# Two loads of the prologue exchanged between engines, the last steps reordered, and the turning of the attention outputs moved ahead of a later slot's keys and values

## The edit

- Middle: in steps 6 to 28 TensorE turns the outputs of slot g-1 right behind the output projection, ahead of the keys and values of slot g+3, and ScalarE copies in that order. VectorE's order is unchanged there.
- Step 29 turns nothing; slot 28 is turned in step 30, behind the scores. In step 29 VectorE makes the low half of the queries before the division.
- The last slot's second head is split by ScalarE and VectorE instead of GpSimd. The rest of the last output projection runs in another order, and the transposed down scales move from step 25 behind it, their copy from VectorE to ScalarE.
- Prologue: VectorE makes the low half of Wk's first chunk, GpSimd that of Wq's first; Wk's last chunk is split wholly by GpSimd, in step -1; the clip loads are issued by ScalarE; the first layernorm's statistics are taken in halves and some of its steps come a step later; the bias transposes come ahead, the output bias later.
- Down projection: the first four tiles are rounded one by one, VectorE takes tiles 0, 4 and 5, and GpSimd adds six of the eight residuals instead of five.

```diff
-POOL_SUMS = 2 * CH - 3
+POOL_SUMS = 2 * CH - 2
-BY_VECTOR = (0, 2)
-WARM = (8, 12)
+BY_VECTOR = (0, 4, 5)
+TILED = 4
+WARM = (13, 11)
...
@@ steps of the prologue @@
-        STATS_STEPS = {-1: 1, 5: 2, 11: 3}
-        LN1_STEPS = {0: (1, 0), 1: (1, 1), 7: (2, 0), 8: (2, 1), 13: (3, 0), 14: (3, 1)}
+        STATS_STEPS = {-1: (1, 0), 0: (1, 1), 7: (2, 0), 8: (2, 1), 11: (3, 0), 12: (3, 1)}
+        LN1_STEPS = {1: (1, 0), 2: (1, 1), 9: (2, 0), 10: (2, 1), 13: (3, 0), 14: (3, 1)}
...
@@ gpsimd @@
             first_rstd(0)
-            wk_low(0)
+            pool.wait_ge(ln_done, 1)
+            first_query_low()
             weight_split("Wk", 1, 1, wk_lo)
             weight_split("Wv", 1, 2, wv_pool)
             weight_split("Wk", 2, 3, wk_lo)
-            pool.dma_start(clips[:, 0:1], clip_x.rearrange("(a n) -> a n", a=1)).then_inc(clip_in, 16)
-            pool.dma_start(clips[:, 1:2], clip_down.rearrange("(a n) -> a n", a=1)).then_inc(clip_in, 16)
...
                 if live(g + 1):
-                    for hd in range(2):
+                    for hd in range(1 if g + 1 == NSLOT - 1 else 2):
                         split(g + 1, hd)
...
-                if g == 1:
-                    wk_low(3)
+                if g == -1:
+                    weight_split("Wk", 3, 4, wk_lo)
...
@@ scalar @@
+            def last_high():
+                n, hd = NSLOT - 1, 1
+                act.wait_ge(exp_done[hd], n + 1)
+                act.wait_ge(pT_in[n % 2][hd], n_turned(n - 2))
+                nc.scalar.activation(prob16[:, n % 2, hd, 0, :, 0:SK], prob[:, n % 2, hd], ACT.Copy).then_inc(last_split_hi, 1)
...
                 if live(g + 1):
                     exps(g + 1, 1)
+                if live(g - 1) and OUT_LAG <= g < NSLOT - 3:
+                    transposed_outputs(g - 1)
                 if live(g + 3):
                     keys_values(g + 3)
-                if live(g - 1):
+                if live(g - 1) and not OUT_LAG <= g < NSLOT - 3:
                     transposed_outputs(g - 1)
+                if g == NSLOT - 2:
+                    last_high()
...
@@ vector @@
             first_stats(0, TP)
...
             aux(0)
             first_normalise()
+            weight_low("Wk", 0, wk_first_lo)
             weight_low("Wv", 0, wv_lo)
             aux(1, banks[3])
...
             aux(2, banks[4])
-            weight_low("Wq", 0, wq_lo)
...
                 if live(g + 2):
                     keys_values(g + 2)
+                if g == NSLOT - 3:
+                    queries(g + 2)
                 if live(g - 1):
                     divide(g - 1)
                 if live(g - 2) and g != NSLOT - 1:
                     transposed_outputs(g - 2)
-                if live(g + 2):
+                if live(g + 2) and g != NSLOT - 3:
                     queries(g + 2)
...
+                if g == NSLOT - 2:
+                    last_low()
...
@@ tensor @@
-            def last_out_slot(i):
+            def last_out(half, i):
...
-                for t in range(TP):
+                for t in (2 * half, 2 * half + 1):
...
                 if live(g + 1):
                     scores(g + 1)
+                if g == NSLOT - 2:
+                    transposed_outputs(g - 2)
                 if live(g + 2):
                     queries(g + 2)
+                if g == -2:
+                    output_bias()
                 if live(g - 1):
                     weighted_values(g - 1)
                 for m in outs(g):
                     out_projection(m)
+                if live(g - 1) and OUT_LAG <= g < NSLOT - 3:
+                    transposed_outputs(g - 1)
                 if live(g + 3):
                     keys_values(g + 3)
                 if g == NSLOT:
-                    last_out_slot(0)
-                if live(g - 1):
+                    last_out(0, 0)
+                    last_out(0, 1)
+                if live(g - 1) and not OUT_LAG <= g <= NSLOT - 3:
                     transposed_outputs(g - 1)
-                transposed_weight(g)
 
             for g in STEPS:
                 step(g)
-            for i in range(1, HALF):
-                last_out_slot(i)
+            for half, i in ((0, 2), (1, 0), (1, 1), (0, 3), (1, 2), (1, 3)):
+                last_out(half, i)
+            down_scales()
...
```

More of the change, by code:

```diff
@@ L184, in build @@
         ident_done, consts_done, swap_done = sem("ident_done"), sem("consts_done"), sem("swap_done")
-        wk_scaled, w_hi, wq_lo, wk_lo, wv_lo, wo_hi, wo_lo = (
-            sem("wk_scaled"), sem("w_hi"), sem("wq_lo"), sem("wk_lo"), sem("wv_lo"), sem("wo_hi"), sem("wo_lo"))
+        wq_scaled, w_hi, wq_lo, wk_lo, wv_lo, wo_hi, wo_lo = (
+            sem("wq_scaled"), sem("w_hi"), sem("wq_lo"), sem("wk_lo"), sem("wv_lo"), sem("wo_hi"), sem("wo_lo"))
+        wk_first_lo, wq_first_lo = sem("wk_first_lo"), sem("wq_first_lo")
         pool_hi, pool_scaled, wv_pool = sem("pool_hi"), sem("pool_scaled"), sem("wv_pool")
@@ L208, in build @@
         split_lo = [sem("split_lo0"), sem("split_lo1")]
+        last_split_hi, last_split_lo = sem("last_split_hi"), sem("last_split_lo")
         pT_in = [[sem(f"pT_in{ring}{hd}") for hd in range(2)] for ring in range(2)]
@@ L224, in build @@
         xqT_in = [sem(f"xqT_in{c}") for c in range(2, CH)]
-        hv_done, h_first = sem("hv_done"), sem("h_first")
+        hv_done = sem("hv_done")
         down_done, y_done, res_done, res_late = sem("down_done"), sem("y_done"), sem("res_done"), sem("res_late")
@@ L281, in build @@
         WT_STEPS = {26: (0,), 28: (1,), 30: (2,), 31: (3,)}
-        WDS_STEP = 25
         CTX_STEPS = {0: 1, 5: 2, 12: 3}
         C_STEPS = {2: 1, 10: 2, 17: 3}
[L285 to L289, removed]
+        XHI_STEPS = {2: (1, 0), 3: (1, 1), 10: (2, 0), 11: (2, 1), 14: (3, 0), 15: (3, 1)}
+        XLO_STEPS = {3: (1, 0), 4: (1, 1), 11: (2, 0), 12: (2, 1), 15: (3, 0), 16: (3, 1)}
+        W_STEPS = {-5: (("Wk", 0), ("Wv", 0), ("Wq", 0)), -4: (("Wq", 1),), -1: (("Wv", 2),), 0: (("Wq", 2),),
+                   1: (("Wv", 3),), 2: (("Wq", 3),)}
+        LOW_STEPS = {-2: ("Wq", 1), 0: ("Wv", 2), 1: ("Wq", 2), 2: ("Wv", 3), 3: ("Wq", 3)}
         WO_STEPS = {3: 0, 6: 1}
@@ L389, in turn_probabilities @@
             def turn_probabilities(n, hd):
-                sp.wait_ge(split_lo[hd], n + 1)
+                if n == NSLOT - 1 and hd == 1:
+                    sp.wait_ge(last_split_lo, 1)
+                else:
+                    sp.wait_ge(split_lo[hd], n + 1)
                 if n >= 2:
@@ L520, in add_bias, with first_query_low @@
                                         ALU.add).then_inc(xb_done, 1)
[L522 to L530, removed]
+            def first_query_low():
+                cols = slice(0, WC)
+                pool.wait_ge(w_hi, hi_count("Wq", 0))
+                nc.gpsimd.tensor_scalar(Wstage["Wq"][:, :, cols], Wstage["Wq"][:, :, cols], WSCALE, 0.0,
+                                        ALU.mult, ALU.add).then_inc(wq_scaled, 1)
+                pool.wait_ge(wq_scaled, 1)
+                nc.gpsimd.tensor_tensor(W16["Wq"][1][:, :, cols], Wstage["Wq"][:, :, cols], W16["Wq"][0][:, :, cols],
+                                        ALU.subtract).then_inc(wq_first_lo, 1)
             def weight_split(name, c, nth, done):
@@ L569, in step @@
                 if live(g + 1):
-                    for hd in range(2):
+                    for hd in range(1 if g + 1 == NSLOT - 1 else 2):
                         split(g + 1, hd)
-                if (g - 1) in STATS_STEPS:
-                    first_rstd(STATS_STEPS[g - 1])
-                if g == 1:
-                    wk_low(3)
+                if g == -1:
+                    weight_split("Wk", 3, 4, wk_lo)
+                if STATS_STEPS.get(g - 1, (0, 0))[1]:
+                    first_rstd(STATS_STEPS[g - 1][0])
                 if g in LN1_STEPS:
@@ L607, in _ @@
                 nc.gpsimd.tensor_tensor(rstd[:, 2 * i:2 * i + 2], veps[:, 2 * i:2 * i + 2], minus_half[:, 0:2], ALU.pow).then_inc(pool_rstd, 1)
-            pool.wait_ge(xq_done, 2)
+            pool.wait_ge(xq_done, 3)
             for g in range(3, CH + 1):
@@ L632, in _ @@
             act.dma_start(bo_row[:, :], bo.rearrange("(a n) -> a n", a=1)).then_inc(bo_in, 16)
+            act.dma_start(clips[:, 0:1], clip_x.rearrange("(a n) -> a n", a=1)).then_inc(clip_in, 16)
+            act.dma_start(clips[:, 1:2], clip_down.rearrange("(a n) -> a n", a=1)).then_inc(clip_in, 16)
             def aux(what, bank=T_bank):
@@ L657, in _ @@
                 aux(what, banks[2 + what])
+            weights_hi(min(W_STEPS) + 1)
             def exps(n, hd):
@@ L751, in _ @@
             nc.scalar.activation(clip_exp[:, :], clips[:, :], ACT.Silu)
+            act.wait_ge(wds_psum, 1)
+            nc.scalar.activation(wd_scale_all[:, :], O_bank[:, 0:DM], ACT.Copy).then_inc(wds_done, 1)
             def round_x(g):
@@ L785, in _ @@
             act.wait_ge(scale_done, 2)
```

(80 more changed lines are left out.)

## What the kernel has to compute

```python
# x (8, 256, 256), ctx (8, 120, 256); 16 heads of 64; FFN width 704
x = x + xattn(layernorm(x), ctx, ctx)      # causal mask, softmax, output projection with bias
x = x + ffn(layernorm(x))

def ffn(x):
    xq = act_fake_quant(x, clip_x)         # scale from the largest |x| of the whole tensor, 8 bits
    h = silu(xq @ wq(w_gate).T) * (xq @ wq(w_up).T)
    return act_fake_quant(h, clip_down) @ wq(w_down).T   # scale from the largest |h| of all
```

## Where the time went without the edit

| | |
|---|---|
| median of 3 executions | 280.44 us (279.36 to 280.71) |
| the profiled execution | 280.0 us, its span 277.8 us |
| TensorE busy | 254.5 us, 92% |
| VectorE busy | 231.3 us, 83% |
| ScalarE busy | 190.9 us, 69% |
| GpSimd busy | 206.1 us, 74% |
| chain that ended last, by engine | PE 55%, DVE 21%, POOL 10%, DMA 5%, ACT 4%, issue 3% |

### One profiled run, no edit

One profiled execution on the slowest core, in us unless ns is written; L12 is line 12 of the kernel. 1 busy time (PEld: TensorE's weight loads), 2 busy tenths in 40 slices (PEclk: granted clock), 3 DMA queues, 4 the chain that ended last, 5 costly groups with the idle time before them and its releaser, 6 DMA issues.

```text
span 277.8 us, 8003 instructions
## 1 busy us (share of the span) xinstructions
PE 254.5 (92%) x3058; PEld 190.1 (68%) x3060; DVE 231.3 (83%) x462; ACT 190.9 (69%) x513; POOL 206.1 (74%) x253
## 2 busy tenths in 40 slices
PE   4986989889999999999999999999998978998792
PEld 4754766667888778888877888887777833443481
DVE  4857799888987899888899899788895776899896
ACT  2457799849778768886867776888882306995580
POOL 5886999977987879999896588987659026666091
PEclk9999799999999999999999999999999999999999
DMA  7974556998687994989786847548697100300035
GB/s 218 345 229 81 113 125 138 140 232 100 155 165 148 147 188 87 155 166 128 116 116 60 116 95 79 78 92 151 97 159 107 28 2 18 58 1 2 0 113 189
DMA packets 95491, 32.90 MB, mean 118 GB/s; under 512 B 84613, under 2 KB 95198, under 8 KB 95454
## 3 DMA queue, kind: packets, MB, share of 16 engines
q1 hardware_dynamic: 95340, 32.39, 62.8%
q10 hardware_dynamic: 50, 0.01, 0.0%
q0 software_dynamic: 64, 0.00, 0.0%
HBM read 9.45 MB, written 2.10 MB: 42 GB/s over the span
## 4 chain that ended last, share of the span: by engine, by line
PE 55%; DVE 21%; POOL 10%; DMA 5%; ACT 4%; issue 3%; ACTq 1%; SPq 0%; POOLq 0%; DVEq 0%
PE high L1134 24%; PE low L1134 10%; PE pv L1134 6%; PE low L1198 5%; DVE peaks L1081 4%; POOL prob L564 4%; PE low L1251 4%; DMA probT<-prob 3%; POOL prob L561 3%; DVE h L1087 2%; DVE y L1101 2%; PE low L1186 2%; DVE hq L1051 2%; DMA ctx_sb<-in_ctx 2%; ACT prob L668 1%
## 5 line engine op out<-in xcount | busy, mean ns | idle before, releaser
L564 POOL TENSOR_TENSOR prob<-prob 128x480 f16<-128x480 f32 x64 | 70.9, 1107 | 5.3
L668 ACT ACTIVATE prob<-low,exp_bias 128x120 f32<-128x120 f32 x256 | 71.2, 361 | 2.2 <-ACT exp_bias L662 0.2
L561 POOL TENSOR_SCALAR prob<-prob 128x480 f16<-128x480 f32 x64 | 40.4, 631 | 24.5 <-ACT prob L668 23.8
L857 DVE TENSOR_REDUCE low<-low 128x4 f32<-128x480 f32 x64 | 39.1, 657 | 13.5 <-PE low L1198 13.4
L1134 PE MATMUL high<-xT,Wq_hi 128*128 128x512 f16 x128 | 38.4, 382 | 0.3 <-DVE Wq_lo L831 0.3
L1134 PE MATMUL pv<-v_hi,probT 120*128 120x65 f16 x512 | 29.0, 193 | 2.0 <-DMA probT<-prob 1.7
L1134 PEld LDWEIGHTS pv<-v_hi,probT 120*128 120x128 f16 x512 | 26.7, 97 | 6.0 <-DMA probT<-prob 1.9
L1134 PE MATMUL low<-Wo_hi,oT_hi 128*128 128x256 f16 x108 | 29.5, 273 | 0.0
L1134 PE MATMUL low<-Wo_hi,oT_lo 128*128 128x256 f16 x108 | 29.4, 272 | 0.0
L1134 PE MATMUL low<-Wo_lo,oT_hi 128*128 128x256 f16 x108 | 29.4, 272 | 0.0
L683 ACT ACTIVATE k_hi<-high,bk_sb 128x240 f16<-128x240 f32 x32 | 14.8, 463 | 21.1 <-PE high L1134 21.0
(11 more groups left out here) (199 smaller groups left out, 735.2 us busy)
## 6 DMA issues: line engine op xcount, KB each, us to landing
x_sb<-in_x SPq DMA_DIRECT2D x4, 512.0 KB, 3.7
out<-y SPq DMA_DIRECT2D x8, 256.0 KB, 2.1
Wk_stage<-in_L_xattn_Wk SPq DMA_DIRECT2D x4, 256.0 KB, 5.9
Wv_stage<-in_L_xattn_Wv SPq DMA_DIRECT2D x4, 256.0 KB, 6.1
Wq_stage<-in_L_xattn_Wq SPq DMA_DIRECT2D x4, 256.0 KB, 6.5
Wo_f<-in_L_xattn_Wo SPq DMA_DIRECT2D x1, 1024.0 KB, 9.6
probT<-prob SPq DMA_TRANSPOSE x64, 3.2
ctx_sb<-in_ctx SPq DMA_DIRECT2D x4, 240.0 KB, 3.8
```

What stands on the lines that cost most here:

```text
L561: nc.gpsimd.tensor_scalar(prob16[:, ring, hd, 0, :, 0:SK], prob[:, ring, hd], 1.0, 0.0, ALU.mult, ALU.add).then_inc(split_hi[hd], 1)
L564: nc.gpsimd.tensor_tensor(prob16[:, ring, hd, 1, :, 0:SK], prob[:, ring, hd], prob16[:, ring, hd, 0, :, 0:SK], ALU.subtract).then_inc(spli ...
L668: last = nc.scalar.activation(prob[:, ring, hd, u], S_bank[hd][:, u * SK:(u + 1) * SK], ACT.Exp, bias=exp_bias[:, ring, hd, u:u + 1], scal ...
L857: nc.vector.tensor_reduce(S_bank[hd][:, 4 * SK:4 * SK + 4], S_bank[hd][:, 0:4 * SK].rearrange("p (u k) -> p u k", u=4), X, ALU.max).then_i ...
```

## Measured

New time over old: 1.0664, so slower.

| | before | after |
|---|---|---|
| median | 279.9 us (279.35 to 280.71) | 298.63 us (298.05 to 298.86) |
| ratio | | 1.0664, 95% interval 1.0626 to 1.0701 |
| profiled execution, its span | 280.0 us, 277.8 us | 298.85 us, 296.7 us |
| TensorE busy | 254.5 us, 92% | 260.5 us, 88% |
| VectorE busy | 231.3 us, 83% | 228.8 us, 77% |

A forecast was written before the change was run, and what follows sets the result against it. The prediction took TensorE, busy without a gap, to set the pace in the middle. From 280.4 us it added 12.5 us for 23 steps and took off 6.0 us of gains at both ends: 286.9, predicted as 287 us, range 280 to 292.

The forecast's parts named there:

- the prologue: Start of the kernel: Wq_lo leaves VectorE's chain, Wk's last low half leaves GpSimd's, clip loads go; gain estimated at 2.5 us.
- the middle: Steps 6 to 28: the turn moved ahead of keys and values waits for VectorE's low half; loss of 12.5 us in all.
- the end of the attention: Last slots: earlier split on two other engines, no 0.53 us wait in step 29, earlier first sum; gain of 2 us.
- The cost of one step: Each of 23 middle steps: TensorE idle from 124.3 to about 124.95 before the turn; taken as 0.55 us.
- the bracket in step 29: Step 29 before the change, without keys and values: TensorE idles 0.53 us for oT_lo ahead of the turn; used as example.
- The down projection: Down projection: one residual addition leaves VectorE and the first tiles are ready sooner; gain of 1.5 us.
- The strongest way to the other side: Middle: VectorE runs ahead once TensorE is late, costing 2 us or less; about 276.5 us; faster by over 0.5%: chance 0.12.

## Afterwards

### Why the prediction was wrong

The main cause of the slower kernel is the order of the middle steps. TensorE turns the outputs of a slot into a single PSUM bank, and may only do so when VectorE has made the low half of the slot before. Ahead of the keys and values this turn comes before that low half in every step; the step grows from 6.04 to 6.76 us. With only this order put back the kernel took 284.25 us instead of 298.63 us; with only this order changed in the kernel before it took 294.9 us instead of 279.6 us; and with the new order kept but VectorE's low half moved to the start of the step, where VectorE idled, it took 285.26 us with steps of 6.04 us.

The direction and this mechanism were forecast: a turn that waits for the low half in each of 23 steps, no work removed, 12.5 us. The prediction of 287 us with a range up to 292 us missed by 11.6 us, in four terms; the largest is the prologue, where a late transfer and the slow clock behind it were put at nothing. Measured between the same points of the two timelines (the scores of slots 7, 8, 30 and 31, the first sum behind the last projection, the largest value of all units, the end) the middle came out 2.9 us dearer than its term, the prologue 4.9 us (a loss of 2.4 us in place of a gain of 2.5 us), the end of the attention 2.1 us, and the rest behind it 2.5 us (1.1 us lost less 0.1 us gained, in place of a gain of 1.5 us). These add up to 12.4 us, 0.8 us more than the miss: the two profiled executions lie 18.9 us apart, while the median after is only 18.2 us above the 280.4 us from which the prediction started.

- The cost of one step was taken as 0.55 us and measured 0.72 us. The prediction derived about 0.65 us from the starts (free at 124.3, turn at 124.95) and then took the smaller 0.53 us of the bracket in step 29. That bracket counts from the modelled end of the last matmul (0.27 us), and the next may start 0.11 us after its start: counted so, the turn is 0.69 us late. Over the 22 steps from slot 8 to slot 30 the loss is 15.4 us, about 3 us more than the 12.5 us of the forecast; in the 23rd, step 6, the wait for the late transfer below covers it.
- The prologue was taken as a pure gain of 2.5 us. Up to the scores of slot 7 it gained 4.0 us. Which of its parts brought this was not run alone, and part of it can be clock: the profiled kernel before ran at a granted clock of 0.50 from 28 to 30 us and 0.74 from 30 to 32 us, the kernel after at 1.00. But the change also puts the second pair's layernorm a step later, and the DMA transpose of its second half with it: TensorE stood 4.4 us for it, and then worked at 1.2 GHz until about 65.8 us. The step that took 6.69 us took 13.11 us. The prediction gave no term to this move: it did not ask when the result of the moved steps is first needed. With these steps alone put back the kernel took 294.31 us, 4.3 us less: 6.3 us came back between slots 7 and 8, and 2.2 us were lost earlier, where TensorE then idled and the granted clock fell to 0.50 from 40 to 42 us.
- The end of the attention was taken as 2 us of gain, and with the end of the loop came out at +0.1 us (-1.1 us and +1.2 us). The scores of slot 31 do start 1.07 us sooner, but they are not what ended last: VectorE comes to their row maxima later, and ScalarE's program has the copy of slot 28's turn ahead of the exponentials and waits 1.9 us for it. The exponentials of slot 31 start 8.1 us behind the scores of slot 30 instead of 7.4 us, and this 0.7 us uses up the 0.6 us that are gained between them and the first sum. With slot 28 turned in step 29 again and VectorE's low half of the queries behind the division, in a kernel without the two losses above, the first sum came 0.77 us sooner (277.66 us against 278.52 us). The split by two other engines did not come earlier either: ScalarE's half starts at 228.02, behind two exponentials and a copy, VectorE's ends at 229.31, and the transpose that needs it starts at 229.88, once SyncE has issued the other head's (228.10 to 229.79).
- The down projection was taken as 1.5 us of gain and gave 0.1 us. The addition that leaves VectorE shortens a path that is no longer the last one; the chain there now runs through ScalarE's rounding of `h`. Ahead of it, between the first sum and the largest value, 1.1 us were lost that the prediction had not looked for. The chain of waits of the kernel after in this part, and below it two rows of the same chain before:

```profile
246.45 2.38 ACT xq L774 x3
...
249.39 1.13 POOL xh L617
...
254.55 2.88 POOL h L625
...
281.54 5.88 ACT hq L808 x4
```

```profile
228.54 2.38 ACT xq L755 x3
...
236.07 2.37 POOL h L621
```

GpSimd's rounding of the late inputs (249.39) now waits for the third chunk instead of the second (`xq_done` 3 instead of 2 in the code), and its first product `h` starts 8.1 us behind ScalarE's first rounding (246.45), where it started 7.5 us behind it before (236.07 and 228.54) and took 2.88 us instead of 2.37 us. This reading comes from the two traces; no kernel was run with that wait alone put back.

The strongest way to the other side, that VectorE runs ahead once TensorE is late and the waits fade, did not happen: the low half follows the division, the division follows the weighted values, and these come late by just as much as TensorE is late. The low half starts 1.15 us behind the last matmul of the weighted values in both kernels, and the 22 steps are alike to 0.01 us.

With both the middle order and the layernorm steps put back, the kernel took 278.52 us, ratio 0.9969 (0.9939 to 1.0) to the kernel before: all the other parts together are worth 0 to 0.6%, where 6 us had been forecast. In its trace the prologue is 1.9 us ahead at the scores of slot 8, near the 2.5 us of the forecast, and the parts behind the loop give 1.1 us of it back.

### What to carry to other kernels

Before an instruction is moved up in the queue of the engine that sets the pace, look up when the last of its conditions is met there, the release of a single buffer by a reader on another engine above all; if that reader idles earlier in the step, move the reader first, and the new order may cost nothing. Price such a wait from the start of the last matmul plus the usual distance to the next one, up to the start of the waiting one, not by the idle time that the profile prints. And for each step number that a change raises, find the first user of the result: one transfer that came a step later cost 6.3 us at its place here, more than the 4.0 us that the prologue had gained up to there. And look at the clock of every profiled execution before a small difference is put down to the work: the kernel before, the kernel after and the one with the layernorm steps put back each had one slow stretch, at another time.

### What the runs showed of the hardware

A wait of 4.4 us on TensorE (56.0 to 60.4 us) was followed by about 5.4 us at a granted clock of 0.50, and matmuls of 512 columns went 0.43 us apart instead of 0.22 us. The step with the wait lost 6.4 us, of which the wait itself is 4.4 us. The clock was low in other places, too: 0.50 from 28 to 30 us in the kernel before, behind a wait of 2.01 us, and 0.50 from 40 to 42 us with the layernorm steps put back, behind a stretch from 36 to 38 us with TensorE busy for 0.88 us. The idle time that the profile shows for a pipelined matmul was 0.16 us smaller than the delay counted from where it could have started (0.53 and 0.69 us), as the last matmul's modelled 0.27 us run over the 0.11 us from one such matmul to the next.
